# The attention pass with the programs of four engines written out

### Which function is being tuned?

```python
scores = jnp.einsum('ehd,ehd->eh', q[src], k[dst])
m = jax.ops.segment_max(scores, dst, num_segments=n)
e = jnp.exp(scores - m[dst])
s = jax.ops.segment_sum(e, dst, num_segments=n)
sa = e / s[dst]
he = (v[src] * sa[:, :, None]).reshape(-1, D)
agg = jax.ops.segment_sum(he, dst, num_segments=n)
```

### What was edited?

On SyncE, TensorE, ScalarE and VectorE the loop over rounds of four groups becomes 52 groups written out, so every column offset and wait value is a constant. The semaphore increments of `held` behind the waits go from these four programs. SyncE still loads the first row of each step's window into a register and addresses the fetch with it. GpSimd keeps its loop. Waits, buffers, order and data are the same. Cut to its core; the other hunks are of the same kinds:

```diff
@@ -3083,7 +3083,11 @@
             def below(g, most):
                 return not isinstance(g, int) or g < most
 
-            def over_groups(engine, do):
+            def over_groups(do):
+                for g in range(GROUPS_T):
+                    do(g, g % RING, g // RING)
+
+            def over_rounds(engine, do):
 
                 rounds = GROUPS_T // RING
                 for b in range(RING):
...
-                over_groups(pool, gather)
+                over_rounds(pool, gather)
...
             def _(sp):
                 def fetch(g, h):
                     for u in range(FEW):
-                        row = sp.value_load(steps.window[0:1, bass.ds(g * FEW + u, 1)], min_val=0, max_val=ROWS - 1)
+                        row = sp.value_load(steps.window[0:1, g * FEW + u:g * FEW + u + 1], min_val=0, max_val=ROWS - 1)
                         sp.dma_start(near[h][:, u * D:(u + 1) * D], k_rows[bass.ds(row, P), :]).then_inc(windowed[h], 16)
 
                 blocks = states.rearrange("(l u) d -> l (u d)", u=STEPS)
 
                 def store(g, h):
                     sp.wait_ge(kept, (g + 1) * FEW)
-                    sp.sem_inc(held, 1)
-                    sp.dma_start(blocks[:, bass.ds(g * (FEW * ROW), FEW * ROW)], staged[h]).then_inc(stored[h], 16)
+                    sp.dma_start(blocks[:, g * (FEW * ROW):(g + 1) * (FEW * ROW)], staged[h]).then_inc(stored[h], 16)
 
                 def do(g, b, i):
                     if below(g, GROUPS_T - 1):
                         if at_least(g, 1):
                             sp.wait_ge(expanded, g * 4)
-                            sp.sem_inc(held, 1)
                         fetch(g + 1, (b + 1) % 2)
                     if at_least(g, 2):
                         store(g - 2, b % 2)
                 fetch(0, 0)
-                over_groups(sp, do)
+                over_groups(do)
...
                     h = b % 2
                     if k == 0:
                         pe.wait_ge(windowed[h], (uses(i, b, 2) + 1) * (16 * FEW))
-                        pe.sem_inc(held, 1)
                     if k % 2 == 0:
                         pe.wait_ge(hot_kept, 2 * g + k // 2 + 1)
-                        pe.sem_inc(held, 1)
                     if k >= 2 or at_least(g, 1):
                         pe.wait_ge(multiplied, 4 * g + k - 1)
-                        pe.sem_inc(held, 1)
                     for j in range(2):
...
-                over_groups(pe, do)
+                over_groups(do)
...
                     for s, which in enumerate((steps.mark, steps.back_mark)):
                         last = nc.scalar.copy(by_step(mark[b % 2][:, s * heads:(s + 1) * heads], HEADS),
-                                              which[:, bass.ds(g * FEW, FEW)].unsqueeze(2).broadcast_to([P, FEW, HEADS]))
+                                              which[:, g * FEW:(g + 1) * FEW].unsqueeze(2).broadcast_to([P, FEW, HEADS]))
                     last.then_inc(spread_marks, 1)
...
-                over_groups(act, do)
+                over_groups(do)
...
                 def look(g, b):
-                    nc.vector.tensor_copy(index[b % RING][:], steps.source[:, bass.ds(g * FEW, FEW)]).then_inc(indexed, 1)
+                    nc.vector.tensor_copy(index[b % RING][:], steps.source[:, g * FEW:(g + 1) * FEW]).then_inc(indexed, 1)
 
                 def make_hot(g, b):
                     if at_least(g, RING):
                         dve.wait_ge(summed, FEW * (g - RING + 1))
-                        dve.sem_inc(held, 1)
...
                 def multiply(g, b, k, i):
                     if k == 0:
                         dve.wait_ge(gathered[b], (i + 1) * (16 * FEW))
-                        dve.sem_inc(held, 1)
                     dve.wait_ge(expanded, 4 * g + k + 1)
-                    dve.sem_inc(held, 1)
                     q = by_step(qv[b][:, 2 * k * PAIR:2 * (k + 1) * PAIR], PAIR, 2)[:, :, 0:D]
                     nc.vector.tensor_tensor(out=q, in0=q, in1=by_step(env.bank[k % 2][:], D, 2), op=ALU.mult).then_inc(multiplied, 1)
...
-                over_groups(dve, do)
+                over_groups(do)
```

More of the change, by code:

```diff
@@ L3248, in keep_hot @@
                         act.wait_ge(hot_up, 2 * g + s + 1)
-                        act.sem_inc(held, 1)
                         if s == 0 and at_least(g, 2):
                             act.wait_ge(expanded, 4 * (g - 1))
-                            act.sem_inc(held, 1)
                         nc.scalar.copy(hot_turned[b % 2][:, s * half:(s + 1) * half], env.bank[4 + s][:, 0:half]).then_inc(hot_kept, 1)
@@ L3314, in make_hot @@
                         dve.wait_ge(summed, FEW * (g - RING + 1))
-                        dve.sem_inc(held, 1)
                     nc.vector.tensor_tensor(out=by_step(hot[b % RING][:], P), in0=env.iota_p[:].unsqueeze(1).broadcast_to([P, FEW, P]),
-                                            in1=steps.local[:, bass.ds(g * FEW, FEW)].unsqueeze(2).broadcast_to([P, FEW, P]),
+                                            in1=steps.local[:, g * FEW:(g + 1) * FEW].unsqueeze(2).broadcast_to([P, FEW, P]),
                                             op=ALU.is_equal).then_inc(hot_made, 1)
@@ L3376, in exponents @@
                     nc.vector.tensor_tensor(out=by_step(weighed_rows[b % 2][:], ROW)[:, :, D + HEADS:], in0=by_step(top, HEADS),
-                                            in1=steps.first[:, bass.ds(g * FEW, FEW)].unsqueeze(2).broadcast_to([P, FEW, HEADS]),
+                                            in1=steps.first[:, g * FEW:(g + 1) * FEW].unsqueeze(2).broadcast_to([P, FEW, HEADS]),
                                             op=ALU.mult).then_inc(topped, 1)
```

### Where does the old version spend its time?

How to read it: one execution, slowest core, us unless ns; L and a number is a source line. 1 busy time by engine, 2 the same in 40 slices (tenths; PEclk the granted TensorE clock), 3 DMA queues, 4 the chain that set the end, 5 groups by cost and what they waited for, 6 DMA issues and landing times. The chain is left out here.

```text
span 7532.0 us, 76440 instructions
## 1 busy us (share of the span) xinstructions
PE 3093.3 (41%) x12803; PEld 1810.4 (24%) x12803; DVE 3776.4 (50%) x9366; ACT 1789.8 (24%) x4594; POOL 3184.4 (42%) x3188
## 2 busy tenths in 40 slices
PE   4474000433335455579500089200120016677648
PEld 3332000311113222244200044000110013555425
DVE  8995444444445555544455342333543344555553
ACT  1173000111111455421122221222210002222212
POOL 0002666334442656400366510566446654444440
PEclk9997555655556677789755599655555558888869
DMA  0002454323332444323455543455434545777730
GB/s 7 0 0 93 148 173 168 119 91 134 134 134 88 147 150 159 131 93 153 142 170 192 176 149 140 145 174 174 144 127 167 185 152 166 255 253 250 255 98 18
DMA packets 379735, 1064.44 MB, mean 141 GB/s; under 512 B 74258, under 2 KB 162612, under 8 KB 333012
## 3 DMA queue, kind: packets, MB, share of 16 engines
q1 hardware_dynamic: 213586, 595.68, 20.8%
q0 software_dynamic: 164688, 466.32, 20.8%
q10 hardware_dynamic: 1330, 0.99, 0.0%
HBM read 541.40 MB, written 521.29 MB: 141 GB/s over the span
## 5 line engine op out<-in xcount | busy, mean ns | idle before, releaser
L789 POOL DMA_INDIRECT out_of<-table,index x936 | 937.5, 1002 | 981.4 <-DVE index L813 710.8
L789 POOL DMA_INDIRECT rows<-table,index x728 | 725.7, 997 | 411.3 <-issue 229.2
L789 POOL DMA_INDIRECT rows<-typed_table,index x520 | 513.8, 988 | 638.1 <-DVE index L813 484.7
L3110 POOL DMA_INDIRECT qv<-qv_table,index x416 | 420.9, 1012 | 447.9 <-DVE index L3310 322.8
L789 POOL DMA_INDIRECT y<-typed_table,index x312 | 322.7, 1034 | 622.3 <-DVE index L813 531.5
L1494 PE MATMUL bank<-x,marks 128*128 128x416 f16 x1664 | 391.5, 401 | 366.4 <-ACT marks L1508 278.0
L828 DVE SCALAR_TENSOR_TENSOR y<-y,by_source_anew,out_of 128x256 f32<-128x256 f32 x897 | 433.9, 484 | 159.5 <-issue 32.2
L1508 ACT ACTIVATE marks<-hot_block,x 128x128 f16<-128x128 f16 x1248 | 371.6, 387 | 393.2 <-DVE marks L1549 362.5
L2163 PE MATMUL bank<-weights,turned_y 128*128 128x512 f32 x800 | 357.5, 596 | 5.5 <-ACT turned_y L2223 5.5
L3187 PE MATMUL bank<-weighed_rows,hot 128*128 128x272 f32 x832 | 283.8, 467 | 176.8 <-ACT y L3285 93.2
L1964 PE MATMUL bank<-weights,out_of 128*128 128x512 f32 x800 | 349.7, 595 | 13.2 <-DVE weights L2012 13.2
(11 more groups left out here) (586 smaller groups left out, 7684.4 us busy)
## 6 DMA issues: line engine op xcount, KB each, us to landing
states<-y SPq DMA_DIRECT2D x156, 1024.0 KB
typed_table<-staged SPq DMA_DIRECT2D x400, 256.0 KB, 2.0
states<-state SPq DMA_DIRECT2D x78, 1024.0 KB
states<-out_of SPq DMA_DIRECT2D x78, 1024.0 KB
wide_states<-y SPq DMA_DIRECT2D x52, 1088.0 KB
near<-k_rows SPq DMA_DIRECT2D x416, 128.0 KB
out_of<-table,index POOLq DMA_INDIRECT x936
rows<-table,index POOLq DMA_INDIRECT x728
```

The source lines that it names most:

```text
L789: pool.indirect_dma_start(out=rows[h][:, u * D:(u + 1) * D], out_offset=None, in_=table, in_offset=bass.IndirectOffsetOnAxis(ap=index[h][: ...
L3110: pool.indirect_dma_start(out=qv[b][:, u * PAIR:(u + 1) * PAIR], out_offset=None, in_=qv_table, in_offset=bass.IndirectOffsetOnAxis(ap=ind ...
```

### What were the times without the change?

| what | value |
|---|---|
| timed, median of 3 runs | 6430.61 us (6429.56 to 6430.99) |
| profiled execution, span | 7532.0 us |
| busy TensorE / VectorE / ScalarE / GpSimd | 3093.3 / 3776.4 / 1789.8 / 3184.4 us |
| key fetches on SyncE's queue, first and last start | 6297.5 and 7206.8 us |
| TensorE idle before the key matmul (line 3175), ended by the key fetch | 98.6 us |
| VectorE idle before the score product (line 3327), ended by that matmul | 165.1 us |
| GpSimd idle before the gather (line 3110), ended by VectorE's index (line 3310) | 322.8 us |

### What did the forecast say?

It took SyncE's instruction work to pace the attention pass, no compute engine being full. Half of 111 us of dropped register operations, less a little, gave about 50 us off the timed 6431 us: 6380 us, range 6300 to 6455 us.

### What happened to the run time?

Run time stayed within half a per cent, down by 0.31%.

| kernel | median, us | fastest to slowest, us | runs |
|---|---|---|---|
| before | 6436.6 | 6419.18 to 6443.49 | 19 |
| after | 6412.32 | 6399.35 to 6444.9 | 19 |

The ratio is 0.9969, 95% interval 0.9960 to 0.9978: faster, by 24 us as the difference of the medians.

The account below looks back on a forecast made before the run.

Parts of the forecast that it names:

- the direction: Whole kernel: faster by over 0.2% at 0.66, within 0.2% at 0.14, slower at 0.20.
- SyncE's work stands in the way of TensorE: Attention pass: SyncE sets the pace with 7 us of fetch instructions a group; TensorE waits for these fetches.
- the size of the term that goes: SyncE's key fetches: two index operations each are dropped, 768 x 144 ns = 111 us of SyncE's profiled time.
- Halving for register work that is dearer in the long profile: SyncE's 111 us: half counted, less a little, as register work is probably dearer in the 7532 us profile; about 50 us.
- SyncE has little slack: SyncE, each group: fetches take 12.3 to 15.2 us, store 0.5 us later, next fetches 1.8 to 2.9 us after the last.
- the computed wait values and the increments: Loop on four engines: the change also drops these and the loop itself; no size given.
- the forecast of 50 us: Whole kernel: about 50 us gained from SyncE's dropped register operations, giving 6380 us.
- the ceiling: Attention pass: gain limited, as 17.5 us a group holds 13.7 us of transfers at DMA share 0.78.
- The feared cost of bringing in the longer programs: Four engines' straight programs, fetched while DMA is busy: 1 us net lost per group gives about 6480 us; slower 0.20.

### Why was the prediction half right?

**The main cause.** The change gained 24 us (ratio 0.9969) because it shortened two links of one chain that sets the pace of the attention pass: store, key fetches, their landing, key matmul, sums, next store. From a store on SyncE to the first key fetch behind it took 1.57 us before and 1.09 us after; from the last fetch issue to the key matmul 5.02 us before and 4.49 us after. With the rest of the chain, two groups took 27.2 us before and 26.1 us after, and the pass 722.3 and 699.8 us. The runs bear it out: with only SyncE and TensorE written out the ratio was 0.9963, the whole gain; with SyncE alone 0.9996 and with TensorE, ScalarE and VectorE alone 0.9993, neither apart from no change. With SyncE, VectorE and ScalarE it was 0.9985, so these two have a part that no link explains. Why a half alone gains nothing was argued from the traces and not tested. That a chain through SyncE set the pace was shown by taking the stores off SyncE, so that a fetch no longer stands behind the sums: the kernel before fell from 6440.86 to 6353.72 us and the changed one to 6340.19 us.

**Right: the direction, and that SyncE's work stands in the way of TensorE.** The prediction said that SyncE sets the pace and that TensorE waits for its fetches. The changed kernel with each fetch's row a constant, which takes the register load and its operations from SyncE but moves the same number of bytes (of other rows), took 6358.88 us, 53 us less again.

**Wrong: the size of the term that goes.** The prediction said the change drops 768 register operations at 144 ns, 111 us of SyncE's time, and counted half. The traces show 416 of those operations still there after it, at 152 ns, and 352 gone: before the change, in an execution as long as the timed ones, the 352 shorter ones took 46 to 77 ns each, 18 us in all. One row had two kinds of operations in it, and its median belonged to the kind that stays. The row's count told it: 768 is 416 plus 352, one for each fetch and one for each fetch in the loop. Halving for register work that is dearer in the long profile had no ground either, as the row's median was 152 ns in that execution too. Even the 18 us did not show where they were looked for: the eight fetches of a group took 9.6 us before and 9.7 us after, over all groups.

**Wrong: that SyncE has little slack.** The prediction saw SyncE busy almost without a break. In an execution as long as the timed ones, it stands some 4 us ahead of nearly every second store (4.1 us on the mean before), held by the sums that ScalarE keeps, so the time goes round a chain of SyncE, the DMA engines and the compute engines; no engine is full in it. A saving on SyncE alone did not move the end by what it saved: with SyncE alone written out the step from store to fetch fell by 0.46 us, the stretch from key matmul to store grew by 0.51 us, and two groups took 27.2 us as before.

**Missed: what the waits of TensorE cost.** The prediction named the computed wait values and the increments and gave them no term. Ahead of a group's first key matmul stand three waits: for the keys, for the turned one-hot matrix and for the products. In the loop each has an increment of 51 ns behind it, and most have a register operation of 32 to 51 ns for the value. In the groups whose fetches a store follows at once, where the trace has every landing (4 to 16 groups a kernel), 0.62 to 0.69 us passed from the last landing of the keys to that matmul in the three kernels with TensorE's loop (the one before, and those with SyncE alone and with SyncE, VectorE and ScalarE written out). It was 0.04 or 0.05 us in the three with TensorE written out (with SyncE, with ScalarE and VectorE, and with all three). The landing itself came 4.2 to 4.5 us after the last issue on the mean in all six, so these waits are what the link to the key matmul lost. The listed instructions add up to 0.22 us, so the stretch is longer than its records. The Trainium skill, in "Perfetto Trace Analysis", section "Per-engine timelines", says that for an instruction of the sequencer alone the profile reports only its execution, and that waiting on the semaphore and passing on the increment lie outside; this trace agrees, with some 0.6 us gone where the records show 0.22. In the groups whose keys had landed early, ScalarE's copy ended the wait: the median gap ahead of that matmul was 0.66 us before, 0.36 or 0.37 us with SyncE and either TensorE or VectorE and ScalarE written out, and 0.07 us after. Whether the increments, the computed values or the loop's turn cost most, no run separates.

That the forecast of 50 us lay no further from the 24 us is luck: half of a term six times too large stood in for waits of TensorE that had none.

**Off: the ceiling.** The prediction gave 13.7 us of transfers a group from a DMA share of 0.78 and a group of 17.5 us. Both came from the profiled execution that ran 17% long. In one as long as the timed ones a group took 13.6 us before at a share of 0.91, 12.4 us of transfers by the same sum; with the stores moved in the changed kernel, at a share of 1.01, two of ScalarE's stores went out 11.6 us apart (5706.11 and 5717.68), less than either sum. The feared cost of bringing in the longer programs did not show: the instruction queues moved 1.45 MB before and 1.86 MB after, at a share of 0.1% at most.

### What carries over to other kernels?

When a median in a row with more instructions than iterations is priced, ask first whether the row holds two kinds, and which of them the change removes. In a program where engines hand work round a ring, find the ring (here store, fetch, landing, key matmul, sums, store) and count what each engine's share of it loses; a saving on one of them can be given back by the others, and taking a wait out of an engine's program order can be worth as much as the register work in it: in the changed kernel moving the store to another engine's queue gained 72 us, and making each fetch's row a constant 53 us. Before a profile's times are used as durations, hold its span against the timed runs: 17% more is another execution.

### What did the runs show of the hardware?

- A key fetch issued by SyncE with a constant row came 0.8 us after the one before it ((6.2 - 0.48) / 7 us in the run with fixed rows, where eight took 6.2 us and one 482 ns), against some 1.3 us with a row loaded from SBUF ((9.66 - 0.34) / 7). The records of a fetch with a loaded row add up to 0.85 us.
- Moving the stores from one queue to another was worth 87 us in the kernel before. The Trainium skill, in "DMA: Bandwidth & Descriptors", section "Issuing engines are not separate DMA queues", says that issuing on several engines saves only the sequencer's time to issue. A store's issue was 0.36 us, 19 us for 52, so by this measurement the move saved more than that. SyncE no longer stood at the store's wait with the fetches behind it: from the last issue of a group to the first of the next 1.8 us passed in place of 4.0 us. The DMA share rose from 0.91 to 1.00 with it.
- After a wait of some 4 us for keys TensorE began its key matmuls at a granted clock of 0.50, its level of 1.2 GHz: in the kernel before the first eight of one such group took 3.54 us, against 1.97 us in the next group, which did not wait for keys.
